# Recommendation tower: one more table group by one-hot lookup in the last block, and all side work at new rounds

### What does this kernel compute?

```python
e = jnp.stack([tbl_0[ids[:, 0]], ..., tbl_39[ids[:, 39]]], axis=1)     # 2048 x 40 x 32
t = jnp.einsum('bpe,pef->bpf', e[:, idx_i, :], W)
p = jnp.einsum('bpf,bpf->bp', t, e[:, idx_j, :])
h = p @ dense_w + dense_b                                              # 780 -> 16
z = (h - mu) * jax.lax.rsqrt(var + LN_EPS) * gamma + beta
h = jnp.concatenate([z, dense_ctx], axis=1)
h = jnp.maximum(h @ W_top1 + b_top1, 0.0)                              # 32 -> 512
h = jnp.maximum(h @ W_top2 + b_top2, 0.0)                              # 512 -> 256
y = h @ W_top3
```

### What does the change do?

The wide group of block 3 is looked up as well, so 25 instead of 26 groups are gathered, and 30 units (10 chunks) are added to the rounds 0 to 10 of block 3. The MLP of block 2, which runs in block 3, begins at round 11 (its products at round 17) instead of round 2 (round 10) and ends at round 48 instead of 35. The chunks are divided anew: of those made in the rounds, ScalarE had 69 and VectorE 23, now ScalarE has 86 and VectorE 16. By the block in whose rounds they are made, VectorE has 8, 7, 0 and 1 chunks, where it had 8, 13, 2 and 0. All tables of rounds are written out anew.

```diff
-WIDE_BLOCKS = (0, 1)
+WIDE_BLOCKS = (0, 1, 3)
@@ BITES
-    {0: (0, 2, FIRST_UNITS, PARTS * CHUNKS), **spread_out(0, WIDE_GROUP, 4, (3, 4, 4, 4, 5, 5, 5)),
-     **spread_out(1, 0, 13, (2, 2, 2, 2, 3, 2, 2, 2, 2, 3, 2)), **spread_out(1, 1, 25, (2, 2, 2, 2, 3, 2, 2, 2, 2, 3, 2)),
-     **spread_out(1, 2, 37, (2, 2, 2, 2, 3, 2, 2, 2, 2, 3, 2))},
-    {**spread_out(1, WIDE_GROUP, 0, (4, 4, 4, 4, 4, 4, 3, 3)), **spread_out(2, 0, 8, (3,) * 8),
-     **spread_out(2, 1, 18, (3,) * 8), **spread_out(2, 2, 41, (3,) * 8)},
...
+    {**spread_out(0, 2, {
+         0: 5, 1: 1}, FIRST_UNITS),
+     **spread_out(0, WIDE_GROUP, {
+         2: 1, 3: 4, 4: 2, 5: 3, 6: 5, 7: 3, 8: 5, 9: 3, 10: 4}),
...
+    {**spread_out(1, WIDE_GROUP, {
+         0: 3, 1: 3, 2: 3, 3: 6, 4: 4, 5: 3, 6: 6, 7: 2}),
+     **spread_out(2, 0, {
+         8: 2, 9: 2, 10: 2, 11: 4, 12: 4, 13: 2, 14: 4, 15: 4}),
...
+    {**spread_out(3, WIDE_GROUP, {
+         0: 2, 1: 3, 2: 3, 3: 2, 4: 3, 5: 4, 6: 2, 7: 2, 8: 3, 9: 2, 10: 4})}]
@@ SQUARES (ScalarE), last two blocks
-    at_rounds(3, 0, (1, 3), (4, 5)) + by_act(3, 1, (4, 5, 7, 8, 12, 13, 14, 17)) +
-    by_act(3, 2, (28, 30, 31, 33, 34, 36, 38, 40)),
-    []]
+    at_rounds(3, 0, (0, 3, 3, 5), (4, 5, 6, 7)) +
+    at_rounds(3, 1, (5, 7, 10, 12, 16, 17, 19, 21), (0, 1, 2, 3, 4, 5, 6, 7)) +
+    at_rounds(3, 2, (26, 28, 29, 33, 33, 35, 41, 45), (0, 1, 2, 3, 4, 5, 6, 7)) +
+    at_rounds(3, WIDE_GROUP, (45, 46, 47, 47), (0, 1, 2, 3)),
+    at_rounds(3, WIDE_GROUP, (2, 5, 5, 6, 7), (4, 5, 7, 8, 9))]
@@ EQUALS (VectorE)
-    by_dve(0, WIDE_GROUP, (3, 4, 5, 7, 8)) + by_dve(1, 0, (18,)) +
-    by_dve(1, 1, (27,)) + by_dve(1, 2, (39,)),
-    by_dve(1, WIDE_GROUP, (1, 2, 3, 4, 5)) + by_dve(2, 0, (11, 12)) + by_dve(2, 1, (17, 19, 20, 21)) +
-    by_dve(2, 2, (43, 45)),
-    by_dve(3, 0, (4, 6)),
-    []]
+    at_rounds(0, WIDE_GROUP, (2, 4, 7, 9), (1, 3, 7, 9)) + at_rounds(1, 0, (11,), (2,)) +
+    at_rounds(1, 1, (23, 32), (3, 7)) + at_rounds(1, 2, (34,), (1,)),
+    at_rounds(1, WIDE_GROUP, (2, 3), (5, 8)) + at_rounds(2, 0, (5, 6, 11), (2, 3, 7)) + at_rounds(2, 1, (13,), (2,)) +
+    at_rounds(2, 2, (38,), (3,)),
+    [],
+    at_rounds(3, WIDE_GROUP, (2,), (6,))]
@@ TURNS_AFTER, last block
-    {i: (b, g) for i, g in {5: 4, 10: 5, 16: 6, 22: 7, 30: 8, 38: 9}.items() ...}
+    {5: (3, 4), 9: (3, 6), 20: (3, 7), 27: (3, 8), 38: (3, 9)}]
@@ MLP_AFTER, last block
-    {2: "center", 3: "variance", 8: "normalize", 10: "up_0_a", 11: "up_0_b", ... 17: "up_3_b",
-     18: "middle_0_0_a", ... 33: "middle_1_3_b", 35: "out"}]
-NORM_AFTER = [None, 23, 14, 7]
+    {11: "center", 12: "variance", 16: "normalize", 17: "up_0_a", 18: "up_0_b", ... 25: "up_3_b",
+     26: "middle_0_0_a", ... 47: "middle_1_3_b", 48: "out"}]
+NORM_AFTER = [None, 24, 15, 14]
```

More of the change, by code:

```diff
@@ L99, in table_no, with at_rounds, spread_out @@
     return HOT_GROUPS if k == WIDE_GROUP else k
[L102 to L114, removed]
+def at_rounds(b, k, places, made):
+    return [(i, (b, k, c)) for i, c in zip(places, made, strict=True)]
+FIRST_UNITS = 18
+def spread_out(b, k, sizes, first=0):
+    at, places = first, {}
+    for i, size in sizes.items():
+        places[i] = (b, k, at, at + size)
         at += size
@@ L117, in spread_out @@
     return places
[L120 to L134, removed]
-BITES = [
-    {0: (0, 2, FIRST_UNITS, PARTS * CHUNKS), **spread_out(0, WIDE_GROUP, 4, (3, 4, 4, 4, 5, 5, 5)),
-     **spread_out(1, 0, 13, (2, 2, 2, 2, 3, 2, 2, 2, 2, 3, 2)), **spread_out(1, 1, 25, (2, 2, 2, 2, 3, 2, 2, 2, 2, 3, 2)),
-     **spread_out(1, 2, 37, (2, 2, 2, 2, 3, 2, 2, 2, 2, 3, 2))},
-    {**spread_out(1, WIDE_GROUP, 0, (4, 4, 4, 4, 4, 4, 3, 3)), **spread_out(2, 0, 8, (3,) * 8),
-     **spread_out(2, 1, 18, (3,) * 8), **spread_out(2, 2, 41, (3,) * 8)},
-    {**spread_out(3, 0, 0, (2, 3, 2, 3, 2, 2, 3, 2, 3, 2)), **spread_out(3, 1, 12, (2,) * 12),
-     **spread_out(3, 2, 39, (2, 3, 2, 3, 2, 2, 3, 2, 3, 2))},
-    {}]
@@ L144 @@
-SQUARES = [
[L145 to L149, removed]
-    at_rounds(3, 0, (1, 3), (4, 5)) + by_act(3, 1, (4, 5, 7, 8, 12, 13, 14, 17)) +
-    by_act(3, 2, (28, 30, 31, 33, 34, 36, 38, 40)),
-    []]
@@ L153 @@
-EQUALS = [
-    by_dve(0, WIDE_GROUP, (3, 4, 5, 7, 8)) + by_dve(1, 0, (18,)) +
-    by_dve(1, 1, (27,)) + by_dve(1, 2, (39,)),
-    by_dve(1, WIDE_GROUP, (1, 2, 3, 4, 5)) + by_dve(2, 0, (11, 12)) + by_dve(2, 1, (17, 19, 20, 21)) +
-    by_dve(2, 2, (43, 45)),
-    by_dve(3, 0, (4, 6)),
-    []]
-TURNS_AFTER = [{6: (0, 4), 15: (0, 6), 21: (0, 7), 29: (0, 8), 37: (0, 9), 47: (1, 3)}] + [
-    {i: (b, g) for i, g in {5: 4, 10: 5, 16: 6, 22: 7, 30: 8, 38: 9}.items() if not (g == WIDE_GROUP and b in WIDE_BLOCKS)}
-    for b in range(1, BLOCKS)]
@@ L164 @@
-for b in range(1, BLOCKS - 1):
-    TURNS_AFTER[b][47] = (b + 1, 3)
+BITES = [
+    {**spread_out(0, 2, {
+         0: 5, 1: 1}, FIRST_UNITS),
+     **spread_out(0, WIDE_GROUP, {
+         2: 1, 3: 4, 4: 2, 5: 3, 6: 5, 7: 3, 8: 5, 9: 3, 10: 4}),
+     **spread_out(1, 0, {
+         11: 1, 12: 3, 13: 1, 14: 1, 15: 2, 16: 3, 17: 1, 18: 1, 19: 3, 20: 1, 21: 3, 22: 1, 23: 3}),
+     **spread_out(1, 1, {
+         24: 3, 25: 1, 26: 1, 27: 1, 28: 2, 29: 3, 30: 3, 31: 3, 32: 3, 33: 2, 34: 2}),
+     **spread_out(1, 2, {
+         35: 3, 36: 1, 37: 2, 38: 2, 39: 3, 40: 1, 41: 1, 42: 1, 43: 1, 44: 1, 45: 1, 46: 1, 47: 5, 48: 1})},
+    {**spread_out(1, WIDE_GROUP, {
+         0: 3, 1: 3, 2: 3, 3: 6, 4: 4, 5: 3, 6: 6, 7: 2}),
+     **spread_out(2, 0, {
+         8: 2, 9: 2, 10: 2, 11: 4, 12: 4, 13: 2, 14: 4, 15: 4}),
+     **spread_out(2, 1, {
+         18: 1, 19: 2, 20: 2, 21: 2, 22: 4, 23: 3, 24: 4, 25: 2, 26: 4}),
+     **spread_out(2, 2, {
+         40: 2, 41: 2, 42: 2, 43: 2, 44: 5, 45: 2, 46: 4, 47: 3, 48: 2})},
+    {**spread_out(3, 0, {
+         0: 2, 1: 1, 2: 1, 3: 3, 4: 2, 5: 3, 6: 2, 7: 2, 8: 2, 9: 4, 10: 2}),
+     **spread_out(3, 1, {
+         13: 1, 14: 5, 15: 4, 16: 2, 17: 1, 18: 1, 20: 1, 21: 3, 22: 3, 23: 1, 24: 1, 25: 1}),
+     **spread_out(3, 2, {
+         39: 2, 40: 2, 41: 2, 42: 2, 43: 2, 44: 3, 45: 3, 46: 1, 47: 4, 48: 3})},
+    {**spread_out(3, WIDE_GROUP, {
+         0: 2, 1: 3, 2: 3, 3: 2, 4: 3, 5: 4, 6: 2, 7: 2, 8: 3, 9: 2, 10: 4})}]
@@ new lines @@
+SQUARES = [
+    at_rounds(0, WIDE_GROUP, (0, 1, 1, 3, 3, 5), (0, 2, 4, 5, 6, 8)) +
+    at_rounds(1, 0, (6, 16, 17, 19, 19, 19, 20), (0, 1, 3, 4, 5, 6, 7)) +
+    at_rounds(1, 1, (21, 22, 22, 23, 24, 25), (0, 1, 2, 4, 5, 6)) +
+    at_rounds(1, 2, (25, 25, 30, 37, 38, 38, 38), (0, 2, 3, 4, 5, 6, 7)) +
+    at_rounds(1, WIDE_GROUP, (39, 39, 41, 44, 44), (0, 1, 2, 3, 4)),
+    at_rounds(1, WIDE_GROUP, (0, 0, 1), (6, 7, 9)) + at_rounds(2, 0, (2, 4, 6, 8, 9), (0, 1, 4, 5, 6)) +
+    at_rounds(2, 1, (11, 13, 17, 17, 20, 22, 22), (0, 1, 3, 4, 5, 6, 7)) +
+    at_rounds(2, 2, (28, 31, 33, 34, 34, 42, 42), (0, 1, 2, 4, 5, 6, 7)) +
+    at_rounds(3, 0, (43, 45, 46, 48), (0, 1, 2, 3)),
+    at_rounds(3, 0, (0, 3, 3, 5), (4, 5, 6, 7)) +
[3 more added lines that the diff above has]
+    at_rounds(3, WIDE_GROUP, (2, 5, 5, 6, 7), (4, 5, 7, 8, 9))]
@@ new lines @@
+EQUALS = [
+    at_rounds(0, WIDE_GROUP, (2, 4, 7, 9), (1, 3, 7, 9)) + at_rounds(1, 0, (11,), (2,)) +
[4 more added lines that the diff above has]
+    at_rounds(3, WIDE_GROUP, (2,), (6,))]
+ACT_MADE = {(b, k): [c for events in SQUARES for _, (b2, k2, c) in events if (b2, k2) == (b, k)]
+            for events in SQUARES for _, (b, k, _) in events}
@@ L166, with act_made @@
+def act_made(b, k):
+    return ACT_MADE.get((b, k), ())
+TURNS_AFTER = [
[4 rows of a table added]
 WIDE_REST_AFTER, WIDE_MIDDLE_AFTER, WIDE_LOW_AFTER = 0, 1, 2
@@ L169 @@
     {},
[12 rows of a table removed]
-NORM_AFTER = [None, 23, 14, 7]
-IDS_AFTER = [{1: 5, 2: 6, 3: 7, 4: 8}, {1: 9, 2: 10, 3: 11, 4: 12}, {1: 13}, {}]
[11 rows of a table added]
+NORM_AFTER = [None, 24, 15, 14]
+IDS_AFTER = [{1: 5, 2: 6, 3: 7, 4: 8}, {1: 9, 2: 10, 3: 11, 4: 12}, {1: 13, 3: 14}, {}]
 LATER_ROWS_AFTER = 8
```

### What did one profiled run look like?

One profiled execution on the slowest core, in us unless ns is written; L12 is line 12 of the kernel. 1 busy time (PEld: TensorE's weight loads), 2 busy tenths in 40 slices (PEclk: granted clock), 3 DMA queues, 4 the chain that ended last, 5 costly groups with the idle time before them and its releaser, 6 DMA issues.

```text
span 585.9 us, 12077 instructions
## 1 busy us (share of the span) xinstructions
PE 568.2 (97%) x5100; PEld 172.9 (30%) x5100; DVE 533.2 (91%) x551; ACT 315.1 (54%) x222; POOL 398.1 (68%) x421
## 2 busy tenths in 40 slices
PE   2989999999999999999999999999999999999997
PEld 0423323223223233322232333322223233223232
DVE  3999999999999999988999999988999999999972
ACT  4569399999958962159666985149801110000002
POOL 6777777777777777777777777777777777770000
PEclk9999999999999999999999999999999999999999
DMA  5788313122320320300231220200312010200100
GB/s 131 189 227 238 69 32 77 24 51 49 86 50 18 83 51 14 86 13 14 52 87 51 50 50 14 51 15 15 76 24 50 14 49 15 52 14 2 37 1 1
DMA packets 31493, 32.57 MB, mean 56 GB/s; under 512 B 9512, under 2 KB 25352, under 8 KB 31440
## 3 DMA queue, kind: packets, MB, share of 16 engines
q1 hardware_dynamic: 17352, 24.37, 15.5%
q0 software_dynamic: 13312, 6.84, 7.0%
q10 hardware_dynamic: 776, 0.60, 0.5%
HBM read 21.21 MB, written 0.07 MB: 36 GB/s over the span
## 4 chain that ended last, share of the span: by engine, by line
PE 90%; DVE 7%; DMA 1%; issue 1%; ACT 0%; SPq 0%; DVEq 0%
PE t_ps L884 38%; PE h_ps L897 31%; PE misc_ps L868 12%; DVE products L735 5%; PE misc_ps L921 4%; PE misc_ps L951 1%; DMA products<-in_tbl 1%; PE t_ps L921 1%; PE t_ps L868 1%; PE misc_ps L933 0%; PE misc_ps L916 0%; DVE one_hot L712 0%; PE t_ps L904 0%; DVE windows L742 0%; DVE products L697 0%
## 5 line engine op out<-in xcount | busy, mean ns | idle before, releaser
L735 DVE TENSOR_TENSOR products<-t_ps,windows 128x1024 f32<-128x1024 f32 x400 | 467.0, 1214 | 28.0 <-PE t_ps L884 25.3
L534 POOL DMA_INDIRECT x_rows<-in_cold_rows,ids_sb x416 | 397.5, 956 | 126.8 <-issue 126.5
L884 PE MATMUL t_ps<-windows,w_sb 32*128 32x512 f32 x1600 | 264.5, 641 | 1.4 <-DVE products L735 1.4
L897 PE MATMUL h_ps<-products,dw_sb 128*16 128x512 f32 x1600 | 211.0, 599 | 0.4 <-DVE products L735 0.4
L571 ACT ACTIVATE one_hot<-hot_ids_h,vectors_sb 125x2048 bf16<-125x2048 f16 x69 | 137.2, 1988 | 4.7 <-PE misc_ps L868 4.7
L577 ACT ACTIVATE one_hot<-one_hot 125x2048 bf16<-125x2048 bf16 x69 | 131.7, 1909 | 2.5 <-ACT h_sb L610 0.6
L884 PEld LDWEIGHTS t_ps<-windows,w_sb 32*128 32x128 f32 x1600 | 88.6, 183 | 110.2 <-issue 58.8
L868 PE MATMUL misc_ps<-one_hot,hot_parts 125*32 125x512 bf16 x1056 | 77.2, 392 | 4.7 <-DVE hot_parts L702 4.1
L897 PEld LDWEIGHTS h_ps<-products,dw_sb 128*16 128x16 f32 x1600 | 26.2, 94 | 152.8 <-issue 92.2
L868 PEld LDWEIGHTS misc_ps<-one_hot,hot_parts 125*32 125x32 bf16 x1056 | 30.8, 100 | 73.1 <-issue 56.9
L586 ACT ACTIVATE windows<-misc_ps 128x512 f32<-128x512 f32 x13 | 7.7, 593 | 73.6 <-PE misc_ps L868 73.5
(11 more groups left out here) (49 smaller groups left out, 92.4 us busy)
## 6 DMA issues: line engine op xcount, KB each, us to landing
x_rows<-in_cold_rows,ids_sb POOLq DMA_INDIRECT x416
hot_ids_h<-hot_ids_dram SPq DMA_DIRECT2D x11, 512.0 KB
windows<-windows SPq DMA_DIRECT2D x40, 128.0 KB
windows<-windows SPq DMA_DIRECT2D x80, 64.0 KB
products<-in_tbl SPq DMA_DIRECT2D x12, 125.0 KB
w_sb<-in_w_rows SPq DMA_DIRECT2D x1, 896.0 KB
dw_sb<-in_dw SPq DMA_DIRECT2D x4, 216.0 KB, 4.9
w_sb<-in_w_rows SPq DMA_DIRECT2D x1, 832.0 KB, 8.2
```

The source lines that it names most:

```text
L534: pool.indirect_dma_start(x_rows[:, g - HOT_GROUPS, t, :], None, cold_rows[:, :], bass.IndirectOffsetOnAxis(ap=rows_sb[:, b, g - HOT_GROUP ...
L735: dve.tensor_tensor(products[:, m % RING, :, :], t_ps[:, m % SLOTS, :, :], factor, ALU.mult).then_inc(multiplied, 1)
L884: last = pe.matmul(t_ps[:, m % SLOTS, at, :], w_sb[s * E:(s + 1) * E, i * P:(i + 1) * P], window(b, ROUNDS[i][s][0])[s * E:(s + 1) * E, :] ...
L897: last = pe.matmul(h_ps[QUAD * s:QUAD * s + D, :], dw_sb[:, GROUP * i + s, :], products[:, m % RING, in_slot(b, i, s // 2).index(s), :], s ...
```

### How fast was the old version?

| measure | before |
|---|---|
| median of three runs | 587.79 us (587.77 to 588.17) |
| profiled execution | 587.74 us, span 585.9 us |
| TensorE (PE) busy | 568.2 us (97%) |
| VectorE (DVE) busy | 533.2 us (91%) |
| ScalarE (ACT) busy | 315.1 us (54%) |
| GpSimd (POOL) busy | 398.1 us (68%) |
| granted TensorE clock | 0.997 |

### What was predicted before the run?

VectorE's two multiplications per round were taken as the bound at 2.43 us, TensorE where a middle MLP stage joins. From 587.79 us, -3.5 (block 1), -1.3 (block 2) and +1.2 (block 3) make -3.6: 584.2 us, range 581.0 to 588.5.

### What happened to the run time?

The edit hardly moved the run time (+0.29%).

The changed kernel took 589.79 us (median of 7 runs, 588.67 to 590.84) against 587.79 us: ratio 1.0029, 95% interval 1.0020 to 1.0039. It became slower by 0.3%; the forecast was 584.2 us.

What follows compares the result with a forecast made beforehand.

Steps and rivals of the forecast that it cites:

- the change list: Whole kernel: work each engine gains or loses, such as 17 more chunks on ScalarE and 30 more units on TensorE.
- Block 0's term: Block 0: VectorE's compared chunks stay at eight, so no change, 0 us.
- late one-hot chunks: Chunks mostly from bunched ScalarE events keep TensorE waiting: twelve half-microsecond waits, about 590 us; chance of slower 0.17.
- Block 3's price: Block 3, rounds 0 to 10: 30 more TensorE units, 7 us, mostly fit its slack; 1.2 us charged.
- a slack of 0.5 us a round: Block 3, rounds 0 to 10: TensorE's estimated 1.9 us against VectorE's 2.43 us leaves 11 x 0.5 us.
- 3.5 and 1.3: Blocks 1 and 2: fewer VectorE comparisons save 3.5 of 6 us and 1.3 of 2 us; TensorE keeps the rest.

### Why was the prediction wrong?

**Main cause: one early unit and one early square in the first rounds of block 0.** The forecast counted block 0 as unchanged, since VectorE makes eight chunks of one-hot comparisons there before and after. In fact the change placed a lookup unit (four small matmuls of TensorE) at round 2, where the last of the three parts of the wide tables is not made yet, and a second square (2 us of ScalarE, a step of a chunk) ahead of the middle part, which VectorE needs to make the last one. TensorE waited 3.65 us there, VectorE 2.80 us after it, and the third round took 8.19 us instead of 4.32. With the first unit back at round 4, that square one round later, and all else of the change kept, the kernel took 584.97 us, 0.9947 (0.9932 to 0.9963) of the time before, where the change as made had 1.0029. One unit moved from round 4 to round 2 in the kernel before made that one slower by 0.40% (590.94 us).

**What the clock added was not separated.** TensorE's granted clock fell to 0.50 (1.2 GHz) at about 41 us in both kernels, behind the short waits of the first two rounds. Before, TensorE then had work without a gap and was at 1.00 again at about 45 us. With the stall it stayed at 0.50 to about 51 us, and the eight matmul records of round 3's matrices took 2.09 us, against 1.14 us in the next round at 1.00. The Trainium skill says in "TensorE: Matmul & The Clock Gate", Part 1: the throttled state is the default and activity releases it. The trace agrees: the clock rose at about 51 us, after TensorE was fed again at 47.2 us. But a longer time at the low clock did not by itself make an execution longer. Of the changed kernel's seven, the two with the lowest mean granted clock (0.991) took 588.67 and 589.02 us, and the five at 0.994 took 589.49 to 590.84 us.

**Step that failed: the change list was read by amounts, not by order.** Block 0's term was put at nothing because its amounts stayed the same; it measured 2.7 us more, and 4.1 us less than that once the unit and the square were put right. The forecast did name late one-hot chunks as the way to lose, about 590 us by a dozen waits of half a microsecond. The time was close to that, but by luck, as the mechanism was another: not a chunk was late but a table part, once, in the opening of the kernel. Once the rounds run, none of TensorE's matmuls shows a wait for a chunk, and only seven of its weight loads do, for 0.3 us or less each.

**Block 3's price was mis-sized: 1.2 us forecast, 3.3 us measured.** The forecast let VectorE set the pace there and gave TensorE a slack of 0.5 us a round, from VectorE's two multiplications of 1.214 us against 1.9 us of TensorE. Both were off. (Its own terms, 7 us of lookup units less 5.5 us of slack, leave 1.5 us, so even its 1.2 us does not follow from them.) Multiplications back to back overlap a little in the records: nineteen of them fill 21.75 us in the last block of the kernel before, 1.145 us each, and the plain rounds there take 2.27 us, not 2.43. The page before hinted at it, with 467.0 us busy for 400 multiplications where 400 times 1.214 us would be 485.6 us.

```profile
544.02 21.75 DVE L735 TENSOR_TENSOR products<-t_ps,windows 128x1024 f32<-128x1024 f32 x19
```

And TensorE's own share is higher than 1.9 us. With the lookup of the wide group in block 3, TensorE set the pace of the eleven rounds that hold it: the chain that ended last has 2.05 us for a round without a unit, and 0.22 us for each unit. With the lookup taken out of the changed kernel, those rounds took 26.43 us with VectorE busy throughout, so TensorE's slack in them was 3.9 us (26.43 less eleven times 2.05), not 5.5. The 30 units are 6.5 us of TensorE and so 2.6 us above the slack; the eleven rounds in fact gave back 2.99 us, and block 3 as a whole 2.58 us. The Trainium skill gives about 216 ns as the gap of back-to-back matmuls of 512 columns ("TensorE: Matmul & The Clock Gate", Part 2, phases on the wall clock). The trace agrees with 0.22 us for each unit, whose four matmuls run side by side.

**The late MLP costs a little too.** The change runs the MLP of block 2 in the rounds 11 to 48 of block 3, where it had 2 to 35, and the forecast gave that nothing. Alone in the kernel before it added 0.16% (0.06 to 0.25), 0.8 us in block 3; with the 2.58 us of the lookup that is about the 3.3 us that the block lost. The last eleven rounds of that block were plain ones of about 2.27 us, and six half stages and the output now stand in them; why the rounds that they left did not gain as much is open.

**What held, and how far it is shown.** Blocks 1 and 2 did become shorter, by 3.5 and 1.2 us, where the forecast had said 3.5 and 1.3. Six chunks of comparisons left VectorE in the rounds of block 1 and two in those of block 2, about 6 and 2 us of its time. That the sizes agree so well is partly luck. The forecast expected TensorE to keep 2.5 us of the 6 us in block 1 as waits. In the traces VectorE's busy time in that block fell by only 3.9 us (131.7 to 127.8 us) and its idle time rose by 0.5 us. All tables of rounds changed in these blocks at once, and no run moved the comparisons alone, so how much of the gain is theirs and how much the new order's is not shown. ScalarE took seventeen more chunks (its busy time rose from 315.1 to 376.1 us) without a visible loss in these blocks, and VectorE waited only 0.6 us in all for GpSimd's gathers. So blocks 1 and 2 gained 4.7 us; 2.7 us in block 0 and 3.3 us in block 3 took more than that away. With the unit and the square put right the time of 584.97 us comes near the forecast of 584.2, but not on its terms: block 0 is then 1.4 us shorter than before, which the forecast did not have and no run explains, and that makes up for most of what block 3 cost beyond its price.

### What carries over to other kernels?

Where work is placed by tables of rounds, list for each moved item what it needs and when that is ready in the trace, first of all in the opening rounds; a lookup unit of 0.2 us placed ahead of its operand held TensorE, which executes its list in order, for 2.6 to 3.7 us. Take the pace of a busy engine from the distance between starts in a stretch without other work, not from the mean duration of one instruction: 1.145 against 1.214 us here took 0.14 us off each round's supposed slack. And when a large rearrangement comes out level, split the two traces by stage before judging it: here two blocks gained 4.7 us and two lost 6.0 us, and two small edits turned the first of the losses into a gain.

### What was not expected of the hardware?

The length of the stretch at the low clock differed between traces with the same opening code and the same stall in it. In the changed kernel the granted clock was at 0.50 from about 41 to 51 us. In the one without the lookup in block 3, whose blocks 0 and 1 have the same code, it fell only while TensorE waited (0.80 in the stretch from 44 to 46 us, 0.50 from 46 to 52 us), some 6.8 us in all. TensorE, faster until then, waited 4.71 us at the unit there instead of 3.65 us. Yet the third round took 8.19 and 8.18 us, and VectorE's wait behind the stall was 2.80 us in both. Which round meets the low clock is thus not fixed by the code alone. Nor does the length of that stretch alone explain the spread of 2 us among the changed kernel's timed executions: those with the lower mean clock were the faster ones. With one unit moved to round 2 in the kernel before it was the other way round, 590.62 to 591.63 us for six executions at 0.991 and 590.24 to 590.86 us for four at 0.997. What sets the spread is open.
